# Turning the context tiles on VectorE instead of TensorE

### Which function is being tuned?

```python
def _L0_xattn_ref(xq, xkv, Wq, Wkv, Wout, bout):
    q = (xq @ Wq.T).reshape(B, SQ, NUM_HEADS, HEAD_DIM)
    kv = (xkv @ Wkv.T).reshape(B, SKV, 2, NUM_HEADS, HEAD_DIM)
    k, v = (kv[:, :, 0], kv[:, :, 1])
    att = softmax(einsum('bxhd,byhd->bhxy', q, k) * scale, axis=-1)
    x = einsum('bhxy,byhd->bxhd', att, v).reshape(B, SQ, H)
    return x @ Wout.T + bout

x = x + _L0_xattn_ref(_layernorm(x), ctx_1024, Wq, Wkv, Wout, bout)
x = x + _L0_attn_ref(_layernorm(x), ...)      # mixer with a prefix product
x = x + _L0_ffn_ref(_layernorm(x), ...)       # 8 experts, capacity 160
```

### What does the change do?

Each context tile is now loaded in four DMAs (eight for the last tile of a batch, which has 65 tokens): features 128a to 128a+127 of every token go to partitions 32a to 32a+31, with 32 tokens on those partitions and the tile's four blocks of 32 tokens side by side. One VectorE instruction (`flip`) transposes the sixteen 32x32 blocks of the tile into a new two-place buffer `cT`; feature 4i+c of a group of 128 ends on partition i of its 32, in column block c. The weights' transposes in the setup stage pick every fourth feature (`"p (f c) -> p c f"`), so that their rows stand in the same order. ScalarE's copy and VectorE's subtraction now read `cT` in SBUF, not a PSUM bank; PE has no turn steps, and the three banks hold keys and values alone. ScalarE waits, before it writes a tile of the next batch, for the last values of the old one. The step lists of the three engines are reordered. The zeroing of the pad column of `cT_hi` and `cT_lo` on GpSimd is gone, since the 65-token tile is written 66 wide.

```diff
--- before.py
+++ after.py
@@ -38,16 +38,17 @@
 ALL_PAIRS = B * PAIRS
 QRING = 4
 LATE = ALL_PAIRS - PERIODS
+BLOCK = 32
+NB = P // BLOCK
 TURNS = [[0, 2, 2, 2], [3, 2, 2, 0]]
 FIRST_TURNS = [3, 3, 4, 0]
 FIRST = len(CHUNKS[0])
 
-PE_STEPS = [("scores", 0), ("mix", 0), ("turn", 0), ("keys", 0), ("probs", 0), ("turn", 1), ("keys", 1), ("probs", 1), ("probs", 2), ("turn", 2),
-            ("values", 0), ("probs", 3), ("turn", 3), ("values", 1)]
-ACT_STEPS = [("turn", 0), ("exp", 0), ("products", 0), ("exp", 1), ("exp", 2), ("keys", 0), ("turn", 1), ("exp", 3), ("high", 0),
-             ("keys", 1), ("high", 1), ("high", 2), ("turn", 2), ("values", 0), ("high", 3), ("turn", 3), ("values", 1)]
-DVE_STEPS = [("max", 0), ("max", 1), ("max", 2), ("max", 3), ("turn", 0), ("keys", 0), ("turn", 1), ("low", 0), ("keys", 1),
-             ("low", 1), ("low", 2), ("turn", 2), ("values", 0), ("low", 3), ("turn", 3), ("values", 1)]
+PE_STEPS = [("scores", 0), ("mix", 0), ("keys", 0), ("probs", 0), ("keys", 1), ("probs", 1), ("probs", 2), ("values", 0), ("probs", 3), ("values", 1)]
+ACT_STEPS = [("exp", 0), ("products", 0), ("exp", 1), ("exp", 2), ("turn", 0), ("keys", 0), ("turn", 1), ("exp", 3), ("high", 0),
+             ("keys", 1), ("turn", 2), ("high", 1), ("high", 2), ("values", 0), ("turn", 3), ("high", 3), ("values", 1)]
+DVE_STEPS = [("max", 0), ("max", 1), ("max", 2), ("max", 3), ("flip", 0), ("flip", 1), ("keys", 0), ("turn", 0), ("flip", 2), ("low", 0), ("keys", 1),
+             ("turn", 1), ("flip", 3), ("low", 1), ("low", 2), ("turn", 2), ("values", 0), ("turn", 3), ("low", 3), ("values", 1)]
 
 
 TURNED = [(0, t) for t in range(FIRST)]
@@ -72,13 +73,11 @@
             KEY_SLOTS[_s, _q, _i] = _free.pop(0)
 
 
-USES = {("turn", n): n for n in range(FIRST)}
-for _s in range(STEPS):
+USES = {}
+for _s in range(2 * B):
     for _i in range(PERIODS):
         for _what, _k in PE_STEPS:
-            if _what == "turn" and _k < len(TURNED_IN[_s, _i]):
-                USES["turn", TURNED_IN[_s, _i][_k]] = len(USES)
-            elif _what in ("keys", "values") and _s < 2 * B:
+            if _what in ("keys", "values"):
                 USES[_what, _s, _i, _k] = len(USES)
 
 
@@ -90,11 +89,23 @@
         self.loads = 0
         self.ring = [ctx.enter_context(nc.sbuf_tensor(f"ring{i}", [P, D], F32)) for i in range(RING)]
         self.ctx_in = [ctx.enter_context(nc.semaphore(f"ctx_in{i}")) for i in range(RING)]
+        self.landed = []
 
     def load(self, sp, b, i):
         place, n = self.loads % RING, TOKENS[i]
+        before = self.landed[self.loads - RING] if self.loads >= RING else 0
+        whole, parts = n // BLOCK, 0
+        for a in range(NB):
+            rows, cols = slice(BLOCK * a, BLOCK * a + BLOCK), slice(P * a, P * a + P)
+            sp.dma_start(self.ring[place][rows, 0:whole * P].rearrange("t (n f) -> t n f", n=whole),
+                         self.context[b, i * P:i * P + whole * BLOCK, cols].rearrange("(n t) f -> t n f", t=BLOCK)).then_inc(self.ctx_in[place], 16)
+            parts += 1
+            if n % BLOCK:
+                sp.dma_start(self.ring[place][BLOCK * a:BLOCK * a + n % BLOCK, whole * P:whole * P + P],
+                             self.context[b, i * P + whole * BLOCK:i * P + n, cols]).then_inc(self.ctx_in[place], 16)
+                parts += 1
+        self.landed.append(before + 16 * parts)
         self.loads += 1
-        sp.dma_start(self.ring[place][0:n, :], self.context[b, i * P:i * P + n, :]).then_inc(self.ctx_in[place], 16)
 
 
 def setup(nc, wkv_hi, wkv_lo, ident, places, x, Wq, Wkv, q_dram, disp):
@@ -192,7 +203,8 @@
                     pe.wait_ge(lo_done, i - 3)
                 src, row = PIECE[i][0:2]
                 for c in range(DC):
-                    mm = pe.transpose(ps[i % 4][:, c * P:(c + 1) * P], src[:, row, c * P:(c + 1) * P], ident[:, :])
+                    piece = src[:, row, :].rearrange("p (f c) -> p c f", c=DC)[:, c, :] if src is wkv else src[:, row, c * P:(c + 1) * P]
+                    mm = pe.transpose(ps[i % 4][:, c * P:(c + 1) * P], piece, ident[:, :])
                 mm.then_inc(turned, 1)
 
             pe.wait_ge(id_ready, 1)
@@ -284,6 +296,7 @@
         ring, ctx_in = places.ring, places.ctx_in
         cT_hi = sb("cT_hi", [P, DC, NTILE * P], F32R)
         cT_lo = sb("cT_lo", [P, DC, NTILE * P], F32R)
+        cT = sb("cT", [P, 2, DC, P])
         k2 = sb("k2", [P, PERIODS * SBANKS, KEYS], F32R)
         v2 = sb("v2", [P, NTILE, H, 2, HD], F32R)
         e = sb("e", [P, SKV])
@@ -303,6 +316,7 @@
         av_ps = ctx.enter_context(nc.psum_tensor("av_ps", [P, 512], F32))
 
         filled, high_done, low_done = sem("filled"), sem("high_done"), sem("low_done")
+        flipped, cT_hi_done, cT_lo_done = sem("flipped"), sem("cT_hi_done"), sem("cT_lo_done")
         zeroed, q_in, qb_done = sem("zeroed"), [sem("q_in0"), sem("q_in1")], sem("qb_done")
         s_done, mx_done, neg_done, exp_done = sem("s_done"), sem("mx_done"), sem("neg_done"), sem("exp_done")
         et_done, e_hi_done, e_lo_done = sem("et_done"), sem("e_hi_done"), sem("e_lo_done")
@@ -327,7 +341,7 @@
             def load(n):
 
                 if n >= RING:
-                    sp.wait_ge(filled, before("turn", n - RING) + 1)
+                    sp.wait_ge(flipped, n - RING + 1)
                 places.load(sp, *TURNED[n])
 
             def store(b):
@@ -382,11 +396,9 @@
                     to = (rows, at, slice(SQ * h, SQ * h + SQ))
                     pool.tensor_tensor(qb_lo[to], q[rows, n % 2, k, :], qb_hi[to].bitcast(F32), ALU.subtract).then_inc(qb_done, 1)
 
-            pool.memset(cT_hi[:, :, NTILE * P - P + TOKENS[-1]:NTILE * P - P + TOKENS[-1] + 1].bitcast(F32), 0.0).then_inc(zeroed, 1)
-            pool.memset(cT_lo[:, :, NTILE * P - P + TOKENS[-1]:NTILE * P - P + TOKENS[-1] + 1].bitcast(F32), 0.0).then_inc(zeroed, 1)
             pool.memset(qb_hi[:, :, :].bitcast(F32), 0.0).then_inc(zeroed, 1)
             pool.memset(qb_lo[:, :, :].bitcast(F32), 0.0).then_inc(zeroed, 1)
-            pool.wait_ge(zeroed, 4)
+            pool.wait_ge(zeroed, 2)
             load_q(0)
             load_q(1)
             for gp in range(QRING - 1):
@@ -415,16 +427,6 @@
                     pe.wait_ge(low_done, n - BANKS + 1)
                 return proj[n % BANKS]
 
-            def turn(n):
-
-                b, i = TURNED[n]
-                tok = TOKENS[i]
-                pe.wait_ge(ctx_in[n % RING], 16 * (n // RING) + 16)
-                out = bank_of(before("turn", n))
-                for d in range(DC):
-                    mm = pe.transpose(out[:, d * P:d * P + tok], ring[n % RING][0:tok, d * P:(d + 1) * P], ident[0:tok, 0:tok])
-                mm.then_inc(filled, 1)
-
             def split3(out, w_hi, w_lo, m_hi, m_lo, first, last):
 
                 pe.matmul(out, w_hi, m_hi, start=first, stop=False)
@@ -434,7 +436,7 @@
             def keys(s, i, k):
 
                 out = bank_of(before("keys", s, i, k))
-                pe.wait_ge(low_done, before("turn", s // 2 * NTILE + CHUNKS[i][-1]) + 1)
+                pe.wait_ge(cT_lo_done, s // 2 * NTILE + CHUNKS[i][-1] + 1)
                 g, at = 2 * (s % 2) + k, CHUNKS[i][0] * P
                 for d in range(DC):
                     w, m = (slice(None), d, slice(g * P, (g + 1) * P)), (slice(None), d, slice(at, at + width(i)))
@@ -499,16 +501,11 @@
                                        start=(i == CHUNKS[0][0]), stop=(i == CHUNKS[-1][-1]))
                 mm.then_inc(av_done, 1)
 
-            pe.wait_ge(zeroed, 4)
-            for n in range(FIRST):
-                turn(n)
             for s in range(2 * B):
                 for i in range(PERIODS):
-                    turns, gp = list(turned_in(s, i)), PERIODS * (s - 1) + i
+                    gp = PERIODS * (s - 1) + i
                     for what, k in PE_STEPS:
-                        if what == "turn" and k < len(turns):
-                            turn(turns[k])
-                        elif what == "keys":
+                        if what == "keys":
                             keys(s, i, k)
                         elif what == "values":
                             values(s, i, k)
@@ -529,13 +526,14 @@
                         score(gp + 1, u)
                 mix(gp)
 
-        def turned_out(n):
-            tok = TOKENS[TURNED[n][1]]
-            return proj[before("turn", n) % BANKS][:, :].rearrange("p (d n) -> p d n", d=DC)[:, :, 0:tok]
-
-        def turned_to(part, n):
+        def turned_at(part, n):
+
             t = TURNED[n][1]
-            return part[:, :, t * P:t * P + TOKENS[t]]
+            return part[:, :, t * P:t * P + TOKENS[t] + TOKENS[t] % 2]
+
+        def flipped_at(n):
+            t = TURNED[n][1]
+            return cT[:, n % 2, :, 0:TOKENS[t] + TOKENS[t] % 2]
 
         def keys_out(s, i, k, sub):
             return proj[before("keys", s, i, k) % BANKS][64 * sub:64 * sub + 64, 0:width(i)]
@@ -576,8 +574,12 @@
```

(31 more changed lines are left out.)

### What did one profiled run look like?

How to read it: one execution, slowest core, us unless ns; L and a number is a source line. 1 busy time by engine, 2 the same in 40 slices (tenths; PEclk the granted TensorE clock), 3 DMA queues, 4 the chain that set the end, 5 groups by cost and what they waited for, 6 DMA issues and landing times. The chain is left out here.

```text
span 2387.7 us, 41352 instructions
## 1 busy us (share of the span) xinstructions
PE 2249.3 (94%) x16124; PEld 2177.3 (91%) x16124; DVE 1303.1 (55%) x2655; ACT 1179.5 (49%) x3158; POOL 545.1 (23%) x1417
## 2 busy tenths in 40 slices
PE   7999999999999999999999999999999584599995
PEld 6999999999999999999999999999999353599995
DVE  5566666666666666665666566656665378200002
ACT  2465666566555666566655665556555330111110
POOL 2122222222222222222222222222222156100001
PEclk9999999999999999999999999999999896799998
DMA  5111111111011102011111111111100430477673
GB/s 212 43 41 25 45 30 37 30 36 39 28 39 28 43 27 48 25 41 34 41 26 41 31 40 30 36 34 32 39 14 8 141 124 0 144 248 258 240 261 101
DMA packets 96913, 163.49 MB, mean 68 GB/s; under 512 B 14912, under 2 KB 25664, under 8 KB 96592
## 3 DMA queue, kind: packets, MB, share of 16 engines
q1 hardware_dynamic: 90576, 149.83, 20.0%
q0 software_dynamic: 6144, 11.02, 2.1%
HBM read 145.02 MB, written 15.79 MB: 67 GB/s over the span
## 5 line engine op out<-in xcount | busy, mean ns | idle before, releaser
L658 DVE TENSOR_TENSOR k<-proj,k 64x384 fp32r<-64x384 f32 (+1 forms) x512 | 293.2, 573 | 394.2 <-ACT k L585 390.7
L430 PE MATMUL proj<-wkv_hi,cT_hi 128*128 128x256 f32 (+1 forms) x1664 | 490.4, 295 | 0.0
L431 PE MATMUL proj<-wkv_lo,cT_hi 128*128 128x256 f32 (+1 forms) x1664 | 469.6, 282 | 0.0
L432 PE MATMUL proj<-wkv_hi,cT_lo 128*128 128x256 f32 (+1 forms) x1664 | 469.5, 282 | 0.0
L430 PE MATMUL proj<-cT_hi,wkv_hi 128*128 128x384 f32 (+1 forms) x1024 | 369.8, 361 | 0.6 <-DVE cT_lo L653 0.5
L598 ACT ACTIVATE e<-s_ps,neg_max 128x384 f32<-128x384 f32 (+1 forms) x512 | 301.2, 591 | 109.7 <-DVE neg_max L672 105.8
L432 PE MATMUL proj<-cT_hi,wkv_lo 128*128 128x384 f32 (+1 forms) x1024 | 353.1, 345 | 0.0
L431 PE MATMUL proj<-cT_lo,wkv_hi 128*128 128x384 f32 (+1 forms) x1024 | 351.6, 343 | 0.0
L406 POOL TENSOR_TENSOR o<-av 128x64 f32<-128x64 f32 x128 | 40.9, 320 | 1309.2 <-ACT av L609 1280.4
L430 PEld LDWEIGHTS proj<-wkv_hi,cT_hi 128*128 128x128 f32 (+1 forms) x1664 | 311.2, 187 | 0.6 <-DVE cT_lo L653 0.6
L431 PEld LDWEIGHTS proj<-wkv_lo,cT_hi 128*128 128x128 f32 (+1 forms) x1664 | 311.5, 187 | 0.0
(11 more groups left out here) (180 smaller groups left out, 3550.7 us busy)
## 6 DMA issues: line engine op xcount, KB each, us to landing
w<-in_L_ffn_W_dram SPq DMA_DIRECT2D x64, 1024.0 KB, 7.8
ring<-in_ctx_dram SPq DMA_DIRECT2D x192, 256.0 KB
q<-q_dram POOLq DMA_DIRECT2D x128, 32.0 KB, 3.0
o_dram<-o SPq DMA_DIRECT2D x64, 64.0 KB, 1.7
ob<-o_dram SPq DMA_DIRECT2D x16, 256.0 KB, 4.0
disp<-zeros SPq DMA_DIRECT2D x1, 2560.0 KB, 16.3
xin<-disp SPq DMA_DIRECT2D x8, 320.0 KB, 7.1
eout<-y POOLq DMA_DIRECT2D x8, 320.0 KB, 3.1
```

The costliest lines, as they stand in the source:

```text
L430: pe.matmul(out, w_hi, m_hi, start=first, stop=False)
L431: pe.matmul(out, w_hi, m_lo, start=False, stop=False)
L432: return pe.matmul(out, w_lo, m_hi, start=False, stop=last)
L658: ins = dve.tensor_tensor(keys_to(s, i, k, sub, 1), keys_out(s, i, k, sub), keys_to(s, i, k, sub, 0).bitcast(F32), ALU.subtract)
```

### How long did it take before?

| what | before |
|---|---|
| median of three runs | 2391.29 us (2388.94 to 2392.73) |
| the profiled execution | 2389.42 us, span 2387.7 us |
| PE busy | 2249.3 us (94%), 16124 matmuls |
| PEld busy | 2177.3 us (91%) |
| DVE busy | 1303.1 us (55%), 2655 instructions |
| ACT busy | 1179.5 us (49%), 3158 instructions |
| POOL busy | 545.1 us (23%) |
| DMA | 96913 packets, 163.49 MB |
| turn of a tile on PE, L425 | 832 matmuls, 768 of them 128x128 with 116.3 us busy |
| copy and subtraction of a turned tile, L580 and L653 | 208 of each |

### What was expected?

The prediction took TensorE to bound the attention stage; removing turns saves 72 to 80 us, so 2391.3 - 77 + 1 gives 2315 us. Range 2298 (bank waits vanish) to 2350 us (VectorE eats half the gain).

### Faster or slower?

Change in run time: -1.3%.

The kernel after the change takes 2359.65 us (median of 4 runs, 2356.39 to 2361.55) against 2392.01 us of the kernel before beside it: ratio 0.9866, 95% interval [0.9849, 0.9883]. That is faster by about 32 us, less than half of the forecast gain of 76 us, and outside the range of 2298 to 2350 us.

The account below looks back on a forecast made before the run.

Parts of the forecast that it names:

- TensorE sets the pace: Attention stage: TensorE is busy for all of 240 us, VectorE 150, ScalarE 144; work leaving TensorE shortens the run.
- a turn holds it for 0.35 us: TensorE, attention stage: some 205 context-tile turns of 0.35 us give 72 us; 0.08 us at about half adds 8 us.
- one average period speaks for all: VectorE: 13 flips per 8 periods of 13.77 us add 1.1 us a period, against 5.2 us free, and fit.
- the slack of 0.7 us: VectorE's second half: last low part ends at 912.96 us, its bank is next written at 913.70, leaving room for one subtraction.
- few waits: Attention stage: ScalarE no longer waits for a turn before its exponentials, so keys come about as early; few waits expected.
- The sum: Whole kernel: 2391.3 - 77 + 1 gives 2315 us.
- The flip's price: VectorE's 128x512 flip per tile: estimated at 0.7 us from the 0.69 us of a subtraction of the same size.
- the 4 us: VectorE rival: 4 us flips need 15.1 us per period against TensorE's 13.77, about 2560 us; slower overall given 0.06.
- The start: Kernel's start: flip, copy and subtraction run in series and may lose some 3 us.
- the loads with four times the packets: Context-tile loads: 512 B packets, four times as many, rings filled two periods ahead; not on the path.

### Why was the prediction wrong?

The kernel after took 2359.65 us where 2315 us (2298 to 2350) was forecast; before it took 2392.01 us.

**The main cause.** The gain on TensorE came in full and more than half of it was given back, because three tiles are turned in one short period of each batch. There the stretch of VectorE's work between the keys' subtraction and the next scores received a third flip (its transpose of a tile) and a third subtraction, the last low part of the probabilities came late, and TensorE's next scores, which overwrite the bank it is read from, waited 2.2 us, once per batch. With that third turn moved to the period with four context tiles, the longest for TensorE, and nothing else changed, the kernel took 2325.94 us; ratio to before 0.9715 instead of 0.9866. That is 34 of the 45 us by which the forecast was missed. With three turns left in that period and only the third flip put ahead of the keys' subtraction, where VectorE was idle, the wait was 1.15 us and the kernel took 2330.89 us.

**That TensorE sets the pace, and that a turn holds it for 0.35 us, 72 to 80 us in all: right.** Without waits the eight periods of a batch take an estimated 107.9 us after (12.90 + 12.94 + 12.92 + 15.18 + 12.93 + 12.93 + 12.90 + 15.07, with the waiting period set to the 12.93 us of the one ahead) against 113.11 before: 5.2 us per batch, 79 us in 15 batches.

**That one average period speaks for all: the step that failed.** It spread 13 flips over 8 periods (1.1 us each against 5.2 us free), read the slack of 0.7 us between the last low part and the next write of its bank from a period with two turns, and expected few waits. The three-turn period is another case. There the keys' subtraction on VectorE starts 7.40 us into the period before and 7.58 us after, as foreseen, but the period itself shrinks from 14.24 to 12.93 us. So the stretch from that subtraction to the next scores loses 1.5 us, and gets 1.8 us more work (one flip, one subtraction). Against these 3.3 us stood 0.7 us of idle time and 0.75 us of slack, which leaves some 1.8 us; 2.2 us were measured. The sum had 1 us for all waits and the start together, though its own text put 3 us on the start alone; the waits alone took 34 us. Taking work off the pacing engine had also brought the deadline nearer; the prediction counted that as pure gain.

**The flip's price, taken as 0.7 us: wrong, and second in weight.** It took 1.09 us, far from the 4 us by which the prediction reckoned with a slower kernel. With the read side by side (which pairs the features with the weights of others) it took 0.69 us, what the prediction took, and that kernel still needed 2339.95 us in its one run, 25 us above the forecast; with half of each flip left out, at 0.62 us a flip, it needed 2340.80 us. From trace to trace the side-by-side read was worth 16.5 us (2354.7 to 2338.2 us): 5.4 us of waits (15 x 0.36 us), about 8.5 us of clock, and 2.9 us at the start. The Trainium skill, Vector Engine (DVE) Microarchitecture Reference, section 3.8 The reshape front-end and per-opcode configuration, says that the 32x32 transpose is "Pipelined to sustain one element per cycle per lane"; by the 0.96 GHz that the Trainium skill gives in VectorE: DVE Perf Modes, section Specifications, an estimate for 512 elements is 0.53 us. The traces agree roughly for the read side by side (0.694 us for 512 elements, 0.539 for 384, so 1.2 ns for each element more) and not for the read with a stride of 16 bytes (1.092 and 0.834 us, 2.0 ns for each element more).

**TensorE's clock: not in the prediction.** Before, the granted clock was at its upper level of 2.4 GHz from 65 to 1887 us. After, it was at the lower level of 1.2 GHz once in six of the 15 batches. The matmuls behind the wait show it (kernel after, a batch with a drop):

```profile
1050.63 0.74 PE L460 MATMUL s_ps<-k,qb_hi 128*128 128x450 f32 x1 [1.25 <-DVE e L688]
1051.18 0.58 PE L461 MATMUL s_ps<-k,qb_lo 128*128 128x450 f32 x1
1051.55 2.82 PE L499 MATMUL av_ps<-e,v 128*128 128x256 f32 x13
```

The same work took 0.47, 0.36 and 1.68 us behind the same wait in a batch without a drop (from 940.50 us). The profile's record of the granted clock has this drop at 1061.8 to 1065.2 us, some 11 us later, where the matmuls are at full speed again. Such a batch takes 111.5 us instead of 110.15, about 8.5 us in all. With the third turn moved (waits of 0.47 us) or its flip put earlier (1.15 us) no batch had one; with the cheaper flips (1.7 to 1.8 us) one batch of 30 had. Behind this: the Trainium skill, TensorE: Matmul & The Clock Gate, section A second HAM failure mode: psum-queue depth-cycling, says that frequent short idles of TensorE between groups of matmuls make its clock fall and rise again. The direction agrees with these traces; the idle stretches here are rare, one group of 2.2 us in 110 us.

**The start, taken as 3 us lost: right in size, the mechanism only in part.** The first scores came at 97.15 us instead of 94.74, although 4.6 us of turns (13 x 0.35) were gone. The trace shows a wait and a lower clock there. At 85.12 us TensorE began a keys' projection after 2.47 us without work, waiting for VectorE to subtract a turned tile, and its next matmuls took 0.58 us each where they took 0.36 us in the kernel with the early third flip: the lower clock again. The kernel with the third turn moved has the same start (2.47 us, 0.58 us, first scores at 98.84 us). In the other three kernels that wait was 1.5 to 1.7 us, no matmul behind it was slow, and the first scores came between 94.24 and 95.06 us. The prediction had flip, copy and subtraction in series, which delays the subtraction that TensorE waits for, but not the clock.

**That the loads with four times the packets stay off the path: right.** From 260 to 1700 us no wait of TensorE, ScalarE or VectorE names them.

The account, from the traces: 79 us gained by TensorE, less 34 us of waits (15 x 2.28), less 8.5 us of clock, less 2.4 us at the start, makes 34 us; the spans differ by 33.0 us, and the last 1 us is not accounted for.

### What carries over to other kernels?

When work leaves the pacing engine, its next deadline for the other engines moves nearer by the same amount; check the slack after the move, in the fullest period of the schedule and not in the average one. A unit of work that comes in lumps (here 3 tiles in one period, 2 in others) should stand in the period with the most room, and its parts in an engine's idle time ahead of the work that others wait for: one changed list was worth as much as the rest of the change. Price an instruction that the trace does not have with its own access pattern in mind.

### What did the runs show of the hardware?

- VectorE's transpose of 32x32 blocks of 4-byte elements took 1.09 us for 128x512 when each row of a block was read with a stride of 16 bytes, and 0.69 us when it was read side by side, the time of a subtraction of that size (0.69 us). A half, 128x256, with the stride took 0.62 us.
- Waits of TensorE of 2.2 us in all (the longest idle stretch of its matmuls 1.25 us), once in about 110 us of otherwise unbroken work, stood ahead of each of the six stretches at half clock in the attention stage; the same waits in the other nine batches were followed by none. With waits of 1.15 us or less no such stretch came. At the start, a wait of 2.47 us stood ahead of matmuls at the lower clock in both kernels that had it, and waits of 1.5 to 1.7 us in none of the other three.
- ScalarE's copy of a 128x512 tile took 0.63 us from SBUF where it took 0.60 us from PSUM, and VectorE's subtraction 0.69 us from either: moving the source into SBUF made neither faster.
